# Row maxima turned by a transposing transfer in a fused attention and expert layer

### What is the reference?

```python
q, k, v = x @ Wq.T + bq, x @ Wk.T + bk, x @ Wv.T + bv      # split into 16 heads of 64
q, k = _apply_rope(q, k)
scores = jnp.einsum('bhqd,bhkd->bhqk', q, k) / sqrt(64)
attn = jax.nn.softmax(scores, axis=-1)
out = jnp.einsum('bhqk,bhkd->bhqd', attn, v)
x = _layernorm(x + out @ Wo.T + bo)
x = _layernorm(x + ffn(x))       # silu(x w1) * (x w2), gated experts plus a shared one
```

### What does the change do?

The transpose of the maxima on TensorE and its ScalarE copy are gone for all heads but the first. SyncE instead issues a transposing transfer of the whole 128x128 `nmax` plane into `nmax_t` when the maxima are complete, waits for it, and then issues the transfer of the row as before. Both stand behind the swap of the same head in SyncE's order. Apart from that, the first half's PV result is copied to `o_sum` by ScalarE, after its exponential of step 11, and no longer by VectorE.

```diff
-    if g + 1 < NB * NH:
-        found[8] = ("m", 0, 0)
...
-        nmax_t = sb("nmax_t", [KT, P], BF16)
+        nmax_t = sb("nmax_t", [P, P], BF16)
...
+            def turn_maxima(g):
+
+                sp.wait_ge(max_done, (g + 1) * KT)
+                sp.wait_ge(mrow_in, g * 16)
+                sp.dma_start_transpose(nmax_t[:], nmax[:, g % 2, :]).then_inc(max_turned, 16)
...
-                    if kind == "m":
-                        sp.wait_ge(e_done, entry(g, turn) + 2)
-                        maxima((g + 1) // 2 % 2, (g + 1) % 2)
+                if g + 1 < NB * NH:
+                    turn_maxima(g + 1)
+
+                    if g:
+                        sp.wait_ge(e_full, entry(g, 0))
+                    sp.wait_ge(max_turned, g * 16 + 16)
+                    maxima((g + 1) // 2 % 2, (g + 1) % 2)
...
-                            if kind == "m":
-                                pe.wait_ge(max_done, g * KT + 2 * KT)
                             pe.wait_ge(e_done, slot_free(at + 1))
-                            if kind == "m":
-                                max_tr(slot, (g + 1) % 2)
-                            elif kind == "v":
+                            if kind == "v":
...
-            def copy_out(g, hp, half, first):
-
-                dve.wait_ge(pv_done, g * 16 + half * 8 + 8)
-                if half == 0 and not first:
-                    dve.wait_ge(scaled, g - 1)
-                dve.tensor_copy(o_sum[:, hp, 4 * half:4 * half + 4, :], o_view).then_inc(out_copied, 1)
+            def copy_out(g, hp):
+
+                dve.wait_ge(pv_done, g * 16 + 16)
+                dve.tensor_copy(o_sum[:, hp, 4:8, :], o_view).then_inc(out_copied, 1)
...
-                    if u == 5:
-                        copy_out(g, g % 2, 0, g < 2)
...
+            def copy_first_half(g):
+
+                act.wait_ge(pv_done, g * 16 + 8)
+                if g > 1:
+                    act.wait_ge(scaled, g - 1)
+                act.activation(o_sum[:, g % 2, 0:4, :], o_view, ACT.Copy).then_inc(out_copied, 1)
...
-                        if kind == "m":
-                            act.wait_ge(mrow_in, g * 16 + 16)
                         act.wait_ge(e_full, at + 2)
                         evac((at + 1) % SLOTS, kind, half, n % 2)
+                    if s == 11:
+                        copy_first_half(g)
```

More of the change, by code:

```diff
@@ L237, in build @@
         scaled = sem("scaled")
+        max_turned = sem("max_turned")
         mrow_in = sem("mrow_in")
@@ L307, in maxima @@
             def maxima(par, h):
-                sp.dma_start(q_aug[MROW[h]:MROW[h] + 1, par, h, :], nmax_t[:]).then_inc(mrow_in, 16)
+                sp.dma_start(q_aug[MROW[h]:MROW[h] + 1, par, h, :], nmax_t[0:KT, :]).then_inc(mrow_in, 16)
+            def turn_maxima(g):
+                sp.wait_ge(max_done, (g + 1) * KT)
+                sp.wait_ge(mrow_in, g * 16)
+                sp.dma_start_transpose(nmax_t[:], nmax[:, g % 2, :]).then_inc(max_turned, 16)
             for k in range(2):
@@ L688, in _ @@
                     if u == 1 and g:
-                        copy_out(g - 1, (g + 1) % 2, 1, False)
+                        copy_out(g - 1, (g + 1) % 2)
                     if u == 2 and g:
                         reciprocals(g - 1, (g + 1) % 2)
-                    if u == 5:
-                        copy_out(g, g % 2, 0, g < 2)
-            copy_out(NB * NH - 1, 1, 1, False)
+            copy_out(NB * NH - 1, 1)
             reciprocals(NB * NH - 1, 1)
@@ L883, in evac @@
                 if kind == "m":
-                    act.activation(nmax_t[:], row_of_max(slot)[0:KT, :], ACT.Copy).then_inc(e_done, 1)
+                    act.activation(nmax_t[0:KT, :], row_of_max(slot)[0:KT, :], ACT.Copy).then_inc(e_done, 1)
                 elif kind == "v":
```

### What does the profiler show before the change?

How to read it: one execution, slowest core, us unless ns; L and a number is a source line. 1 busy time by engine, 2 the same in 40 slices (tenths; PEclk the granted TensorE clock), 3 DMA queues, 4 the chain that set the end, 5 groups by cost and what they waited for, 6 DMA issues and landing times.

```text
span 918.6 us, 21036 instructions
## 1 busy us (share of the span) xinstructions
PE 851.1 (93%) x8074; PEld 530.8 (58%) x8201; DVE 844.1 (92%) x1373; ACT 718.3 (78%) x1416; POOL 550.1 (60%) x334
## 2 busy tenths in 40 slices
PE   3899999999999999999999999999998799999995
PEld 1245555555555555555555555555557679999995
DVE  5989999999999999999999999999965589999997
ACT  2489999999999999999999999999994533333330
POOL 2788888878888888778888887788443100000000
PEclk9999999999999999999999999999999899999999
DMA  5253223332322233333222233333111000000000
GB/s 164 52 156 80 59 60 70 81 70 61 69 59 60 59 70 68 75 70 70 60 59 59 59 70 74 73 65 70 36 24 47 2 1 13 12 12 13 12 12 24
DMA packets 60533, 51.75 MB, mean 56 GB/s; under 512 B 42258, under 2 KB 46354, under 8 KB 60306
## 3 DMA queue, kind: packets, MB, share of 16 engines
q1 hardware_dynamic: 60434, 50.41, 23.9%
HBM read 6.08 MB, written 2.10 MB: 9 GB/s over the span
## 4 chain that ended last, share of the span: by engine, by line
PE 42%; ACT 24%; issue 22%; DVE 7%; POOL 2%; DMA 1%; SPq 1%; ACTq 0%; POOLq 0%; DVEq 0%
ACT prob L920 16%; PE ring L378 15%; PE pE L454 15%; PE pO L406 9%; ACT qk_raw L891 7%; DVE nmax L666 5%; PE ring L531 1%; PE pE L386 1%; POOL qk_cos L997 1%; ACT xT L949 1%; DMA qk_aug<-qk_aug 1%; POOL qk_swap L1001 0%; POOL qk_rope L1008 0%; DMA xT<-in_xT 0%; DVE stat L747 0%
## 5 line engine op out<-in xcount | busy, mean ns | idle before, releaser
L666 DVE TENSOR_REDUCE nmax<-ring 128x1 bf16<-128x1024 f32 x512 | 604.1, 1220 | 24.3 <-PE ring L378 24.3
L920 ACT ACTIVATE prob<-pE 128x512 bf16<-128x512 f32 x1024 | 554.8, 611 | 18.4 <-PE pE L454 8.3
L454 PE MATMUL pE<-qk_aug 128*128 128x512 bf16 x902 | 327.8, 381 | 29.8 <-ACT prob L920 17.4
L378 PE MATMUL ring<-qk_aug 128*128 128x512 bf16 x1019 | 310.5, 387 | 10.0 <-DMA qk_aug<-qk_rope 6.8
L406 PEld LDWEIGHTS pO<-vt,prob 128*128 128x128 bf16 x4096 | 198.5, 98 | 111.5 <-DVE o_sum L674 14.2
L406 PE MATMUL pO<-vt,prob 128*128 128x65 bf16 x4096 | 229.1, 194 | 0.9 <-DVE o_sum L674 0.4
L454 PEld LDWEIGHTS pE<-qk_aug 128*128 128x128 bf16 x1024 | 94.9, 97 | 84.0 <-ACT prob L920 62.5
L997 POOL TENSOR_TENSOR qk_cos<-qk_raw,cos 128x1024 bf16<-128x1024 bf16 x62 | 131.6, 2124 | 17.0 <-DVE qk_rope L661 12.5
L378 PEld LDWEIGHTS ring<-qk_aug 128*128 128x128 bf16 x1024 | 88.4, 98 | 91.7 <-DVE nmax L666 28.4
L1066 POOL TENSOR_TENSOR rstd<-var,power 128x4 f32<-128x4 f32 x16 | 16.1, 1009 | 203.9 <-DVE var L734 190.7
L1008 POOL TENSOR_TENSOR qk_rope<-qk_cos,qk_swap 128x1024 bf16<-128x1024 bf16 x62 | 131.6, 2123 | 10.8 <-POOL qk_swap L1001 5.4
(11 more groups left out here) (103 smaller groups left out, 791.6 us busy)
## 6 DMA issues: line engine op xcount, KB each, us to landing
qk_swap<-qk_raw SPq DMA_DIRECT2D x128, 128.0 KB, 2.3
qk_aug<-qk_rope SPq DMA_DIRECT2D x128, 128.0 KB, 2.4
out_dram<-arena SPq DMA_DIRECT2D x8, 256.0 KB, 2.3
raw_w<-in_w_upT SPq DMA_DIRECT2D x4, 384.0 KB, 3.4
qk_aug<-nmax_t SPq DMA_DIRECT2D x64, 2.0 KB
xtok<-in_xtok SPq DMA_DIRECT2D x1, 1024.0 KB
qk_aug<-qk_aug SPq DMA_DIRECT2D x62, 2.0 KB, 1.9
xT<-in_xT SPq DMA_DIRECT2D x1, 768.0 KB, 6.0
```

The lines of the kernel that those rows point to most:

```text
L378: mm = pe.matmul(ring[:, r, half * 512:half * 512 + 512], q_aug[:, par, h, q * P:q * P + P], k_aug[:, par, h, half * 512:half * 512 + 512] ...
L454: pe.matmul(pE[:, at % SLOTS, :], k_aug[:, par, h, kt * P:kt * P + P], q_aug[:, par, h, qh * HALF:qh * HALF + HALF], start=True, stop=True ...
L666: dve.tensor_reduce(nmax[:, hp, q:q + 1], ring[:, r, :], AX.X, ALU.max, negate=True).then_inc(max_done, 1)
L920: act.activation(prob[:, s % PBUF, :], pE[:, at % SLOTS, :], ACT.Exp, scale=SCALE).then_inc(e_done, 1)
```

### How fast was the old version?

| | |
|---|---|
| median of 3 runs | 920.35 us |
| the profiled execution's own time | 920.72 us |
| its span | 918.6 us |
| busy: TensorE, VectorE, ScalarE, GpSimd | 851.1, 844.1, 718.3, 550.1 us |
| granted TensorE clock, mean | 0.99 |
| step 0 product of an odd and of the next even head | 501.58 and 511.88 us |
| VectorE copy of half a PV result, 128x260 | 128 times, 419 ns |
| ScalarE exponential 128x512 | 1024 times, 611 ns |
| ScalarE copy of the maxima, 8x128 | 0.27 us |
| GpSimd operations of 128x1024 (cosine, sine, add) | about 2.12 us each |
| GpSimd bias and scaling | 1.12 and 1.05 us |
| TensorE's wait for VectorE's copy of PV, each head | 0.2 us |

### What happened to the run time?

Run time went up by 5.6%.

| | before | after |
|---|---|---|
| median | 919.35 us (4 runs, 918.15 to 921.72) | 971.43 us (4 runs, 970.13 to 973.5) |
| ratio to before | | 1.0565 (95% interval 1.0535 to 1.0596) |
| profiled execution, its span | 920.72, 918.6 us | 973.5, 971.4 us |
| span up to the issue of the row of head 3 | 65.7 us | 70.2 us |
| from there to the row of head 59 | 576.7 us | 627.1 us |

The account below looks back on a forecast made before the run. It took the path of the maxima and the loop through GpSimd, 22.1 us per pair against 20.6, as the bound, not engine loads. About 1.4 us for each of 30 pairs, some 42 us, gave 962 us, range 936 to 992.

Parts of the forecast that it names:

- no engine's load moves the period: Attention: VectorE loses a 0.42 us copy, TensorE the transpose; ScalarE swaps a 0.27 us copy for one of 0.35 to 0.4.
- the row lands too late for the next head: Maxima's row, held behind the swap in SyncE's queue, lands 0.4 us late for odd heads, 2.1 us for even ones.
- the loop through GpSimd takes 22.1 us: Per pair: spreads landed 5.1 us after head start, GpSimd 10.65, swap 1.3, transfers 5.1; 22.1 us against 20.6.
- this costs about 1.4 us in each of 30 pairs: Attention's regular pairs: the longer loop adds about 1.4 us to each of 30, some 42 us in all.
- the kernel could reach 907 us: Opposite case: transpose lands under 2 us, rows in time, TensorE saves 0.2 us per head; about 907 us; faster 4%.

### Why was the prediction right in its mechanism and off in its terms?

**The main cause.** The maxima's transpose adds 2.4 us to a loop in SyncE's queue that had about 1.4 us to spare. The loop is the issue of an even head's row of maxima, the spreads (the transfers that lay finished rotary rows into `qk_aug`), GpSimd's rotary work and bias for a later pair, the swap (the transfer that exchanges the halves of a projection), and again the row; the maxima's transfer is issued only behind the swap, and the row only once it has landed. An undisturbed pair of heads (all its transfers at their usual lengths) went from 20.58 to 21.65 us, the mean pair from 20.59 to 22.39 us, and 28 pairs times 1.8 us are 50.4 of the 52.8 us that the span grew (918.6 to 971.4 us). Three runs show it: issuing the same transfer ahead of the swap brought 971.4 us to 924.1 us; the transfer alone, without the moved copy, took 971.2 us; and the kernel before took 970.8 us once two idle transfers of 1.2 us each held its spreads back, with its maxima transposed by TensorE as ever.

A fourth run limits this. With the pair's big transposing transfer one head later, the loop had about 0.3 us to spare, and the kernel still took 946.1 us. The kernel before with one idle transfer had about as long a loop and took 929.9 us. Between 100 and 600 us TensorE waited 15.0 us for rows in the first and 0.9 us in the second. This points to a cost of its own for the row that comes late to its head, where the loop doesn't set the pace; no run separates it, and its size stays open.

**That no engine's load moves the period: right.** The moved copy is 0.38 us on ScalarE, as estimated (0.35 to 0.4 us). With this copy moved and nothing else, the kernel took 918.97 us against 919.23 us.

**That the row lands too late for the next head, by 0.4 us for odd heads and by 2.1 us for even ones: right for the even heads, not for the odd ones.** In undisturbed pairs the row for the odd head came 9.93 us after the even one's, not late at all, and the row for the even head 11.7 us after the odd one's. TensorE waited for the row in 25 even heads, 1.35 us in the median, and in 8 odd ones: in head 1 and in seven whose transposing transfer was slow (landing after 3.1 to 4.1 us). The maxima's transposing transfer was taken at 3.0 us, from one that carries eight times the data and lands in 3.1; it lands in 2.3 us. In the traces the larger one lands 0.7 us later (medians 3.07 and 2.33 us), while both take 1.2 us to issue. The Trainium skill, page "DMA: Bandwidth & Descriptors", section "Anatomy of one DMA — SWDGE (gpsimd) path", gives a fixed part of about 2.0 us plus the bytes at 436 GB/s. That is for transfers issued by GpSimd, and these come from SyncE, but estimated by it 2 KB would take 2.0 and 128 KB 2.3 us, and the traces agree within 0.1 us (1.9 us; 2.3 and 2.4 us). For the transposes they agree less: estimated by it the one of 32 KB would take 2.1 us and the one of 256 KB 2.6 us; 2.3 and 3.1 us were measured, and that decides.

**That the loop through GpSimd takes 22.1 us: right in kind, 0.45 us too long.** It closes at 21.65 us. From the transpose's issue to the row's it took 2.4 us and not 3.1, and from there to the head's first product 1.8 us and not 2.0. From that product to GpSimd's add, which the last spread frees, it took 5.5 us and not 5.1 (in the queue the spreads follow the row's issue, not the head's start). The other terms, 10.65 us of GpSimd and 1.3 us of swap, were as measured. The same section of the Trainium skill says that a wait on a semaphore happens at the issuing sequencer, ahead of dispatch. The traces agree: while SyncE waits for the bias, the transpose behind it is not issued although its maxima are complete (the last one it needs was done at 504.26 us in one head of the changed kernel, and the issue came at 505.94 us).

**That this costs about 1.4 us in each of 30 pairs, some 42 us (962 us): this is the step that missed, by 9 us.** It was 1.8 us per pair. (The predicted loop of 22.1 us less the old pair of 20.6 us would be 1.5 us.) The floor, the undisturbed pair, grew by only 1.07 us; the other 0.73 us per pair, some 21 us over the 28 pairs, come from single disturbances. By the timelines 15.6 us of them lie between the row's issue and GpSimd's add, in 15 pairs, where a spread or the big transpose was issued or landed late. 4.0 us lie between the swap and the next row, where the maxima's transpose was slow to issue (eight of them in the regular stretch took 1.9 to 2.55 us instead of 1.19 us), and 1.6 us are waits of GpSimd's bias and add. Two such issues:

```profile
421.63 2.48 SPq L301 DMA_DIRECT2D qk_aug<-qk_rope  x2
...
527.56 2.55 SPq L313 DMA_TRANSPOSE nmax_t<-nmax  x1
```

Usually these take 1.21 and 1.19 us. In the kernel before SyncE had slow issues too (16 between 75 and 635 us were over 0.2 us above the median of their kind), but its median pair was 20.58 us, since the loop's slack and the engines' queues of ready work took them in. A loop without slack passes them on. In the kernel with the transpose ahead of the swap, ten transposes were slow as well (1.8 to 2.4 us), and its mean pair was 20.67 us. The prediction had priced the loop with one fixed length for each transfer. That it came within 9 us is in part luck: it took the loop 0.45 us too long and left out 0.73 us of disturbances. With the true loop and no disturbances, 1.07 us for 30 pairs, it would have said about 952 us.

**That the kernel could reach 907 us if both rows were in time, by saving TensorE's wait of 0.2 us per head for VectorE's copy of PV: this term was wrong too.** With the copy moved alone, that wait disappeared and the kernel kept its time and its 10.29 us per head; ScalarE was then busy 183.1 of 185 us, and TensorE's list of waits is headed by ScalarE's exponential.

### What carries over to other kernels?

A queue that issues in program order is an engine of its own: add up, around each closed loop that passes through it, issue times, landings and the work of others between them, and compare the sum with the period that the busy engines set. An idle engine does not show how much of such a loop is free; the gaps between its steps do. In the kernel before these were 0.9 us between the swap and the row and 0.5 us by which the spreads had mostly landed ahead of GpSimd's add. A transfer whose input is ready early belongs ahead of one that must wait, and once a loop has no slack, price its transfers above their medians.

### What did the runs show of the hardware?

- A 128x128 bf16 transposing transfer within on-chip memory took 1.19 us of SyncE to issue and landed 2.3 us after its start; the 128x1024 one took 1.26 and 3.1 us. A plain row of 2 KB took 0.6 to 0.7 us to issue and landed in 1.9 us. TensorE's first product followed the issue of the row it waited for by 1.8 us.
- The slow issues of the maxima's transpose (up to 2.55 us) are not spread at random. In the changed kernel they fell on the rows of heads 11, 12, 17, 27, 33, 43, 44, 49 and 59, so most recur 16 or 32 heads apart. Why was not tried, and it stays open.
- The granted clock of TensorE, a share of 2.4 GHz, was 0.99 in each of three stretches of 185 us from 100 to 655 us of the changed kernel, against 1.00 in each of the same stretches before. It does not carry the result: with the transfer alone, which took the same time and in which TensorE waited as much for the rows (28.9 and 30.6 us between 100 and 600 us), the stretch from 285 to 470 us was at 1.00.
